# Another order for all engine queues, a coefficient with its own semaphore, and no decay copies, in a cross-attention and FFN kernel

### Which function is being tuned?

```python
# x, ctx: (4, 1024, 512); 4 heads of 128; q = layernorm(x), k = v = ctx
gate_input = concat([q, k, v]);  igate = gate_input @ ig_kernel + ig_bias;  fgate = ...
log_D = cumsum-difference of log_sigmoid(fgate) + igate, causal
D = exp(log_D - max(log_D));  C = (q k^T / sqrt(128)) * D
normalizer = max(abs(C.sum(-1)), exp(-max_log_D))
h = (C / (normalizer + 1e-6)) @ v
x = x + headwise_layernorm(h) * outnorm_weight
# BitLinear: activations rounded to 8 bits by their row maximum, weights to -1, 0, 1 by their mean
y = layernorm(x)
x = x + bitlinear(silu(bitlinear(y, w_gate)) * bitlinear(y, w_up), w_down)   # 512 -> 2048 -> 512
```

### What was edited?

The call lists of the DMA queue, TensorE, ScalarE, VectorE and GpSimd stand in another order, and so do the buffer lists that go with them. `keep_decay` goes: `fade_state` reads the decay out of `bc`, and the load of the next `bc` waits for it. `x1_scale` writes `xs` ahead of `cgu`, and `cgu` gets a semaphore that the first `silu` of a tile waits for. `h_scale` writes `hs` ahead of `dq`. In the opening, quarters 0 and 1 of the up weights are rounded by VectorE and not by GpSimd, and `keep_warm` runs 130 pairs of matmuls and not 139. GpSimd's `residual` and `x1_rstd` of a group's first tile, with VectorE's `x1_stats` of it, go to the end of the iteration before.

```diff
 spread_rows (DMA queue):
                     sp.wait_ge(qw_ready, ct_ready_at)
+                    sp.sem_inc(sp_turn, 1)
+                    sp.wait_ge(st_faded, ct_ready_at)
 silu (ScalarE):
+                if j == 0:
+                    act.wait_ge(cgu_ready, g * 4 + (b + 1))
 x1_scale (VectorE):
+                dve.wait_ge(dve_seq, s)
+                V.tensor_scalar(xs[:, b:b + 1], q2[:, 2:3], -127.0, r2[:, 0:1], ALU.mult, ALU.mult).then_inc(xs_ready, 1)
                 if live(silus_at):
                     dve.wait_ge(silu_done, silus_at)
-                V.tensor_scalar(cgu[:, b, :], mw127[:, 0:2], q2[:, 1:2], None, ALU.mult)
-                dve.wait_ge(dve_seq, s)
-                V.tensor_scalar(xs[:, b:b + 1], q2[:, 2:3], -127.0, r2[:, 0:1], ALU.mult, ALU.mult).then_inc(xs_ready, 1)
+                V.tensor_scalar(cgu[:, b, :], mw127[:, 0:2], q2[:, 1:2], None, ALU.mult).then_inc(cgu_ready, 1)
 fade_state (GpSimd):
-                G.tensor_tensor(state[:, r, :], state[:, r, :], decay[:, r].broadcast_to([P, NH, VW]),
+                G.tensor_tensor(state[:, r, :], state[:, r, :], bc[:, r, 1, P - 1].broadcast_to([P, NH, VW]),
                                 ALU.mult).then_inc(st_faded, 1)
 iteration (VectorE), from its middle:
-                keep_decay(now, 0)
                 x1_stats(former, 3, slot_former)
-                decay_argument(now, 0)
                 multiply(former, 1, 0)
                 x1_scale(former, 3)
-                result(oldest, 3, slot_oldest)
                 multiply(former, 1, 1)
-                keep_decay(now, 1)
-                x_stats(coming, 2, slot_coming)
                 convert_h(former, 0)
                 multiply(former, 1, 2)
                 state_update(former, 3)
+                decay_argument(now, 0)
+                keep_floor(now)
                 decay_argument(now, 1)
                 multiply(former, 1, 3)
                 weigh(now, 0)
+                weigh(now, 1)
+                x_stats(coming, 2, slot_coming)
+                result(oldest, 3, slot_oldest)
                 h_max(former, 1)
-                weigh(now, 1)
                 h_scale(former, 1)
...
                 state_update(now, 0)
-                h_scale(former, 2)
+                x1_stats(now, 0, slot_now)
+                multiply(former, 3, 0)
                 weigh(now, 3)
 iteration (GpSimd), its end:
                 weigh_q(now, 1)
-                fade_state(former, 3)
                 x_rstd(coming, 1)
                 x_rstd(coming, 2)
                 weigh_q(now, 2)
-                fade_state(now, 0)
+                weigh_keys(now, 0)
+                weigh_keys(now, 1)
                 head_scale(now, 0)
                 x_rstd(coming, 3)
-                weigh_keys(now, 0)
-                weigh_keys(now, 1)
+                fade_state(now, 0)
                 weigh_q(now, 3)
+                residual(now, 0, slot_now)
+                x1_rstd(now, 0)
 opening (VectorE):
                 weigh(0, 1)
+                weight_round(1, 1)
                 state_update(0, 0)
+                weight_round(1, 0)
 opening (GpSimd):
-                weight_round(1, 1)
...
-                weight_round(1, 0)
```

More of the change, by code:

```diff
@@ L63 @@
     ("q0", 2), ("q1", 2), ("q2", 2), ("q3", 2), ("gates", 2), ("xq0", 1), ("rows", 2), ("xq1", 1),
[1 row of a table removed]
[1 row of a table added]
 ]
 TP_ORDER = [
-    ("q0", 1), ("q1", 1), ("q2", 1), ("q3", 1), ("gates", 1), ("xq0", 0), ("rows", 1), ("xq1", 0),
-    ("xq2", 0), ("xq3", 0)
+    ("xq3", -1), ("q0", 1), ("q1", 1), ("q2", 1), ("q3", 1), ("gates", 1), ("xq0", 0), ("rows", 1),
+    ("xq1", 0), ("xq2", 0)
 ]
 CLOSING_TP = [
-    ("xq0", 7), ("xq1", 7), ("xq2", 7), ("xq3", 7)
+    ("xq3", 6), ("xq0", 7), ("xq1", 7), ("xq2", 7), ("xq3", 7)
 ]
@@ L448, in iteration @@
                 load_x(coming, 0)
+                load_k(coming)
                 turn_h(oldest, 2)
-                load_k(coming)
+                load_x(coming, 1)
                 store(oldest, 0)
                 load_v(now, 0)
+                spread_rows(now, 0)
                 store(oldest, 1)
-                load_x(coming, 1)
+                turn_h(oldest, 3)
+                load_x(coming, 2)
+                spread_rows(now, 1)
+                spread_rows(now, 2)
+                spread_rows(now, 3)
+                turn_h(former, 0)
+                store(oldest, 2)
                 load_v(now, 1)
                 load_v(now, 2)
[L457 to L461, removed]
-                store(oldest, 3)
[L463 to L467, removed]
+                load_v(now, 3)
+                load_x(coming, 3)
+                store(oldest, 3)
                 turn_h(former, 1)
@@ L488, in opening @@
-                spread_rows(0, 1)
+                load_quarter(1, 3)
                 load_v(0, 0)
                 load_x(1, 2)
-                load_k(1)
+                spread_rows(0, 1)
+                spread_rows(0, 2)
+                spread_rows(0, 3)
+                load_v(0, 1)
+                load_quarter(2, 0)
+                load_v(0, 2)
                 load_x(1, 3)
-                spread_rows(0, 2)
                 load_x(2, 0)
-                load_v(0, 1)
-                load_v(0, 2)
@@ L497, in opening @@
[L497 to L500, removed]
                 load_quarter(2, 1)
                 load_quarter(2, 2)
+                load_quarter(2, 3)
+                load_k(1)
+                load_v(0, 3)
+                load_v(1, 0)
+                load_x(2, 1)
+                load_v(1, 1)
                 load_x(2, 2)
-                load_quarter(2, 3)
-                load_v(1, 0)
-                load_x(2, 3)
@@ L522, in closing @@
                 load_v(7, 0)
                 store(5, 1)
+                spread_rows(7, 0)
+                spread_rows(7, 1)
+                spread_rows(7, 2)
+                turn_h(5, 3)
                 load_v(7, 1)
+                spread_rows(7, 3)
                 load_v(7, 2)
-                spread_rows(7, 0)
-                turn_h(5, 3)
-                spread_rows(7, 1)
+                turn_h(6, 0)
                 store(5, 2)
                 store(5, 3)
+                turn_h(6, 1)
@@ L790, in iteration @@
                 transpose_xq(now, 2)
-                gate_up(now, 1, 2)
-                transpose_xq(now, 3)
             def opening():
-                keep_warm(14)
+                keep_warm(18)
                 transpose_xn(0, 0)
-                keep_warm(10)
+                keep_warm(4)
                 transpose_xn(0, 1)
-                keep_warm(1)
                 score(0, 0)
-                keep_warm(1)
+                transpose_xn(0, 2)
                 score(0, 1)
-                transpose_xn(0, 2)
-                keep_warm(1)
+                keep_warm(2)
                 transpose_xn(0, 3)
@@ L1139, in iteration @@
                 x_norm(coming, 0, slot_coming)
+                round_h(former, 0, 0)
+                silu(former, 1, 1)
+                round_x(former, 2)
+                x1_less_mean(former, 3, slot_former)
+                round_h(former, 0, 1)
+                copy_xqT(former, 2)
+                round_x(former, 3)
+                silu(former, 1, 2)
+                copy_xqT(former, 3)
+                x_norm(coming, 1, slot_coming)
                 silu(former, 1, 3)
-                x_norm(coming, 1, slot_coming)
                 copy_qT(coming, 0)
@@ L1155, in iteration @@
                 abs_sums(now, 0)
+                copy_qT(coming, 2)
+                silu(former, 2, 2)
                 use_exp()
                 exp_decay(now, 2)
-                copy_qT(coming, 2)
+                exp_decay(now, 3)
+                norm_heads(now, 0)
                 use_silu()
-                silu(former, 2, 2)
-                norm_heads(now, 0)
+                silu(former, 2, 3)
+                copy_scores(coming, 2)
                 x_norm(coming, 3, slot_coming)
[L1163 to L1167, removed]
                 silu(former, 3, 0)
                 copy_qT(coming, 3)
-                copy_scores(coming, 3)
                 round_h(former, 2, 0)
                 silu(former, 3, 1)
-                abs_sums(now, 1)
                 round_h(former, 2, 1)
-                x1_less_mean(now, 0, slot_now)
-                round_x(now, 0)
+                copy_scores(coming, 3)
                 silu(former, 3, 2)
-                norm_heads(now, 1)
-                silu(former, 3, 3)
                 use_exp()
                 exp_soft(coming)
+                abs_sums(now, 1)
                 log_soft(coming)
+                x1_less_mean(now, 0, slot_now)
+                use_silu()
+                silu(former, 3, 3)
+                norm_heads(now, 1)
+                round_x(now, 0)
                 copy_xqT(now, 0)
                 abs_sums(now, 2)
-                use_silu()
                 silu(now, 0, 0)
```

(165 more changed lines are left out.)

441 lines of the change are left out of this document (201 added, 240 removed), and 2 rows, old and new, of the table OPENING_TP.

### Where does the old version spend its time?

The page is one execution under the profiler, slowest core; times in us unless marked ns, Lnnn a source line. Parts: engine busy times, 40 slices in busy tenths (PEclk is TensorE's granted clock), DMA queues, the critical chain, the costliest instruction groups (busy, mean ns, idle before and its releaser), DMA issues.

```text
span 630.0 us, 12242 instructions
## 1 busy us (share of the span) xinstructions
PE 556.9 (88%) x3332; PEld 354.2 (56%) x3332; DVE 490.5 (78%) x1366; ACT 473.6 (75%) x746; POOL 321.6 (51%) x515
## 2 busy tenths in 40 slices
PE   8885686979899998999999999999999999999985
PEld 8775554555546655655546655655556564455432
DVE  2256786876898789978998789878998789988872
ACT  3768677585979778896889688986889688876731
POOL 4077772444673566474563566375655466345200
PEclk9989898998999999999999999999999999999998
DMA  8988202520754256520763265522663044423224
GB/s 325 379 284 302 101 2 94 175 52 1 214 147 128 51 132 195 158 50 17 217 145 104 50 181 153 150 50 42 214 163 92 6 119 121 129 48 87 69 50 116
DMA packets 100768, 80.53 MB, mean 128 GB/s; under 512 B 69248, under 2 KB 85760, under 8 KB 98176
## 3 DMA queue, kind: packets, MB, share of 16 engines
q1 hardware_dynamic: 100160, 79.71, 43.8%
q10 hardware_dynamic: 576, 0.44, 0.3%
HBM read 54.84 MB, written 8.52 MB: 101 GB/s over the span
## 4 chain that ended last, share of the span: by engine, by line
PE 32%; DVE 27%; ACT 15%; issue 13%; POOL 9%; DMA 2%; DVEq 1%; SPq 1%; ACTq 1%; POOLq 0%
PE GU L717 12%; PE ACC L732 6%; DVE st_b L1597 3%; PE AT L681 3%; DVE amax L1688 3%; ACT work L1067 3%; DVE FF L1669 2%; DVE q L1641 2%; PE AT L664 2%; ACT xqT L1121 2%; POOL pb L2160 2%; PE AT L610 2%; PE AT L607 2%; DVE state L1613 2%; DVE CT L1571 2%
## 5 line engine op out<-in xcount | busy, mean ns | idle before, releaser
L717 PE MATMUL GU<-WQ,xqT 128*128 128x512 bf16 x1024 | 237.8, 381 | 11.1 <-DVE FF L1669 9.4
L717 PEld LDWEIGHTS GU<-WQ,xqT 128*128 128x128 bf16 x1024 | 98.1, 98 | 123.8 <-DVE FF L1669 16.1
L732 PE MATMUL ACC<-WQ,FF 128*128 128x512 bf16 x512 | 117.1, 382 | 5.8 <-DMA FF<-FF 5.7
L1099 ACT ACTIVATE FF<-GU,cgu 128x512 f32<-128x512 f32 x128 | 86.4, 685 | 17.6 <-PE GU L717 17.2
L1669 DVE TENSOR_TENSOR FF<-FF,GU 128x512 f32<-128x512 f32 x128 | 86.4, 681 | 16.3 <-ACT FF L1099 10.6
L732 PEld LDWEIGHTS ACC<-WQ,FF 128*128 128x128 bf16 x512 | 50.0, 98 | 63.8 <-DMA FF<-FF 7.5
L1107 ACT ACTIVATE FF<-FF,hs 128x1024 int16<-128x1024 f32 x64 | 72.4, 1148 | 10.6 <-DVE hs L1700 8.3
L1067 ACT ACTIVATE work<-AT,pb 128x128 f32<-128x128 f32 x128 | 48.1, 457 | 20.6 <-POOL pb L2163 20.6
L664 PE MATMUL AT<-vext,CT 128*128 128x129 f32 x256 | 51.2, 291 | 12.6 <-DVEq L1618 5.5
L2125 POOL TENSOR_TENSOR qw<-qT,bc 128x512 f32<-128x512 f32 x28 | 36.0, 1284 | 45.4 <-DMA bc<-gate_rows 45.0
L664 PEld LDWEIGHTS AT<-vext,CT 128*128 128x128 f32 x256 | 39.9, 199 | 17.8 <-DVE CT L1584 5.0
(11 more groups left out here) (118 smaller groups left out, 1046.0 us busy)
## 6 DMA issues: line engine op xcount, KB each, us to landing
bc<-gate_rows SPq DMA_DIRECT2D x32, 512.0 KB, 4.4
xin<-in_x SPq DMA_DIRECT2D x32, 256.0 KB, 5.2
kT<-in_ctx_t SPq DMA_DIRECT2D x8, 1024.0 KB, 6.8
vext<-in_ctx SPq DMA_DIRECT2D x32, 256.0 KB, 5.4
out<-FF SPq DMA_DIRECT2D x32, 256.0 KB, 4.4
WQ<-in_w_gate SPq DMA_DIRECT2D x4, 1024.0 KB, 13.1
FF<-in_w_up SPq DMA_DIRECT2D x4, 1024.0 KB, 20.8
WQ<-in_w_down SPq DMA_DIRECT2D x2, 1024.0 KB, 11.8
```

The lines of the kernel that those rows point to most:

```text
L717: last = nc.tensor.matmul(dst, xqT[:, b, P * k:P * (k + 1)], w[:, k, 512 * j:512 * (j + 1)], start=(k == 0), stop=(k == KC - 1))
L732: last = nc.tensor.matmul(ACC[:, :], hT[:, b % 2, P * k:P * (k + 1)], WD[:, 4 * place(2, k // 4) + k % 4, :], start=(k == 0), stop=(k == J ...
L1099: nc.scalar.activation(sg[:, j % 2, :], GU[:, 2 * (j % 2), :], ACT.Silu, scale=cgu[:, b, 0:1]).then_inc(silu_done, 1)
```

### How fast was the old version?

| | before |
|---|---|
| median of 3 runs | 631.89 us (630.95 to 632.34) |
| profiled execution: own time, span | 631.78 us, 630.0 us |
| TensorE matmul busy | 556.9 us (88%) |
| VectorE busy | 490.5 us (78%) |
| ScalarE busy | 473.6 us (75%) |
| GpSimd busy | 321.6 us (51%) |
| DMA read and written | 54.84 MB, 8.52 MB |
| mean granted TensorE clock | 0.986 of full speed |

### Did it help?

Run time went down by 3.5%.

| | before | changed |
|---|---|---|
| median, this measurement | 632.12 us (630.95 to 636.48, 4 runs) | 611.25 us (610.98 to 612.03, 4 runs) |
| ratio to before | 1 | 0.9649 (95% interval 0.9609 to 0.9689) |
| span of the profiled execution | 630.0 us | 609.2 us |

What follows compares the result with a forecast made beforehand. The prediction took TensorE to be close to the bound where most of the change acts, with VectorE only part of the path. It summed 4 + 2 + 1 = 7 us off 631.89, so 625 us, range 615 to 634 us.

Steps and rivals of the forecast that it cites:

- TensorE near its bound in the loop: Loop: TensorE's matmuls are busy 65.06 of 70 us, so another order could win at most some 25 us in five iterations.
- VectorE's small work, 4 us: On VectorE, decay copies and waits in cgu writes go, up to 19 us; a quarter is counted, 4 us.
- The loop's order, 2 us for the keys on GpSimd: GpSimd's key products move ahead of the power, so the state step can start earlier: 0.4 us an iteration, 2 us.
- The opening, 1 us: In the opening GpSimd gives up two rounding passes, counted as 1 us of gain.
- The way to the other side: Loop: the first residual ending GpSimd's list delays the next row statistics 1.4 us in each of five iterations: 639 us.

### Why was the prediction right about the side and wrong about the size?

The forecast was 625 us, 7 us of gain, in 615 to 634 us; measured were 611.25 us, ratio 0.9649 (0.9609 to 0.9689). The side was right, two of the three terms of the sum were much too small, and the main cause in the loop was not in it: a pair of ScalarE's table loads is gone from each iteration, in an order of the lists in which this pays. With that pair put back at its old place, together with the `exp_decay` that it served, the changed kernel took 620.79 us, so 9.5 of the 20.9 us hang on it. Another 4.5 us hang on two roundings of weights that moved from GpSimd to VectorE in the opening. Some 7 us of the opening were not traced to single calls.

**TensorE near its bound in the loop: right.** Its 65 us of matmuls in 70 us were said to leave at most 25 us over five iterations. The loop's period, from the first numerators of one group to those of the next, fell from 69.68 to 67.60 us, about 10 us over five, and TensorE's listed matmul waits fell from about 18.8 to 12.1 us in four periods, with a granted clock of 1.00 in both.

**VectorE's small work, 4 us: near in size, by a guessed share.** With every rewritten call (xs, the factor with which ScalarE rounds a tile, written ahead of the coefficient cgu; no decay copies) but the old order the kernel took 629.78 us for 632.53 us, ratio 0.9958 (0.9933 to 0.9983). That is 2.8 us, and the loop's period stayed at 69.70 us: in the old loop this work was not what TensorE waited for. Of the up to 19 us that were to go, 15.2 us went in the changed kernel, as cgu still takes 326 ns a write. That cgu stood behind GpSimd, which the forecast called probable, fits the trace of the kernel before, where each of the 17 long writes of cgu ends with a pass of GpSimd.

**The loop's order, 2 us for the keys on GpSimd: the step that failed first.** The keys did move ahead of the power, but the state step behind them was not waiting for them: from the first numerators to the first state step TensorE took 12.73 us before and 12.34 us after, nearly all of it other matmuls. TensorE's waits at the state steps before, 2.9 us in four periods, were all put down to ScalarE (us in total, times, longest):

```profile
PE AT L681 <- ACT work L1067: 2.1, 4, 0.6
PE AT L681 <- ACT gate_parts L1005: 0.8, 4, 0.2
```

What the forecast left out of its sum stands in ScalarE's list. The new order runs two `exp_decay` calls under one table and so saves a pair of loads of 1.28 us each in every iteration. This and the rest of the new order only pay together:

- with the pair joined in the old order, the kernel took 631.58 us, ratio 0.9983 (0.9953 to 1.0013), period 69.54 us. ScalarE was busy 10.4 us less in four periods and waited as much longer, 9.1 us of it for TensorE and 2.0 us for VectorE; it still waited 17.3 us for xs and 11.2 us for `weigh`;
- with the new order and the pair put back at its old place, the kernel took 620.79 us, ratio 0.983 (0.9763 to 0.9896), period 69.53 us. VectorE held ScalarE up much less (3.5 us for xs in four periods), but TensorE had two new waits for ScalarE, 6.3 us in all, beside the second load of the pair;
- with both the period is 67.60 us.

So the main cause of the loop's 2.08 us a period is the joined `exp_decay` together with the new order; either alone gives 0.15 us at most. What in the new order it needs is argued and not shown: there ScalarE's waits for xs fell from 16.1 to 3.4 us in four periods, and its wait of 10.4 us for `weigh` is gone from the list, so the old loop looks like one with two limits of nearly the same length, ScalarE's list and VectorE's deliveries. Which of the moved calls of VectorE, GpSimd and TensorE are needed was not tried one by one, and the joined calls were not run with the rewritten calls in the old order.

The Trainium skill, "ScalarE: Activation LUTs", section "What ACT_TABLE_LOAD costs", gives about 1283 ns for a load; the traces agree, with a mean of 1283 ns. It counts a whole switch at about 2.66 us; the traces differ, with 1.31 us from the end of the call ahead of a load to the start of the call behind it (median of the switches, before and after). The same page of the Trainium skill, section "Table sets: the hidden batching unit", says: "Batch activation calls by set, not by function." The runs agree only where ScalarE is what is waited for: the same joining was worth 9.5 us in the new order and nothing measurable in the old.

**The opening, 1 us: mis-sized by a factor of twelve.** The first numerators of group 2 start at 186.29 us in place of 198.24 us. About 3 us of it are the two quarters that VectorE rounds: with them back on GpSimd the kernel took 615.78 us, 4.5 us more, and group 2 came at 189.41 us. The forecast saw that GpSimd gave up two passes and did not follow what stood behind them in its list, the statistics that lead to xs. The rewritten calls are worth 1.8 us up to there, measured in the old order. Two other candidates fell: gates that come 1.7 us later cost 0.4 us in the end, and a third `weigh` that comes late again costs 0.8 us by the median, both about as small as the spread of the runs. The remaining 7 us or so were not put down to single calls, and their cause stays open. The pair of table loads that the opening has less, and the new order of the DMA queue, were not tried alone. The nine pairs of unused matmuls (`keep_warm`) that are gone are an unlikely cause: in the kernel before, each run of them behind the first numerators ends in a wait of TensorE of 0.4 to 3.2 us for other work.

**The way to the other side did not come.** The first residual at the end of GpSimd's list was to hold up the next row statistics by 1.4 us an iteration. In the changed kernel GpSimd comes to these statistics early and itself waits 1.4 us for VectorE there in each period (the wait in brackets):

```profile
271.87 0.19 POOL L2075 TENSOR_SCALAR va<-mv_a 128x1 f32<-128x1 f32 x1 [1.38 <-DVE mv_a L1464]
```

### What carries over to other kernels?

When a change reorders the lists of all engines, count first what the new lists hold fewer of: a table load at each switch between `exp` and `silu` is a fixed price, 1.28 us here, that no duration in the rows of the moved calls shows. Two changes to a loop that several engines share can pay only together, as here, where each alone gave at most 0.15 us a period and both gave 2.08 us; then an experiment with only one of them shows nothing, and the test is the square of both, each with and without the other. In a warm-up part, an event that comes earlier is worth only what is left of it at the next group, so follow the lead from stage to stage before it is counted.

### What did the runs show of the hardware?

TensorE's clock fell behind a wait in the middle of the loop. With an extra pair of table loads in ScalarE's list ahead of `norm_heads`, TensorE waited 1.78 us, and the eight matmuls of `gate_up` that followed took 3.40 us where eight take 1.89 us at the full clock; the granted clock of the 7.3 us behind the wait was 0.77, so part of them ran at 1.2 and not 2.4 GHz. In the loop of the kernel before, whose longest matmul wait was 1.0 us, it was 1.00. This is the kernel with the extra pair (start, us; the wait in brackets):

```profile
268.89 0.50 PE L607 MATMUL AT<-qT,kT 128*128 128x136 f32 x2 [1.78 <-ACT work L1062]
270.99 3.40 PE L719 MATMUL GU<-WQ,xqT 128*128 128x512 bf16 x8
```

So 2.6 us of loads cost 3.2 us a period.

A product of VectorE with two operands in SBUF can stand still behind a pass of GpSimd. In the opening of the changed kernel one `weigh` takes 2.23 us, where the other 31 take 0.67 to 0.69 us, while GpSimd rounds a quarter of the weights. VectorE:

```profile
36.98 2.23 DVE L1569 TENSOR_TENSOR CT<-CT,scores 128x512 f32<-128x512 f32 x1 [0.77 <-ACT CT L1039]
```

and GpSimd:

```profile
36.70 1.97 POOL L2185 TENSOR_SCALAR WQ<-WQ,w_factor 128x2048 int16<-128x2048 f32 x1
```

GpSimd ends at 38.67 us, and VectorE 0.54 us later, a little less than the 0.67 us of the quickest `weigh`. The Trainium skill, "SBUF — State Buffer", section "SBUF: two separate sides", calls the port pair that the two share an exclusive lock for which the other engine fully blocks; these two rows agree with it.

Even a write of 128x2 by VectorE can be held. In the kernel before, 17 of the 32 writes of cgu took over 0.7 us, and each of them ended 0.02 to 0.03 us behind a pass of GpSimd over a whole tile or a quarter of the weights; the other 15 took 0.21 to 0.23 us. One of the 17, and the pass of GpSimd beside it:

```profile
324.67 0.80 DVE L1653 TENSOR_SCALAR cgu<-mw,q 128x2 f32<-128x2 f32 x1
324.40 1.04 POOL L2175 TENSOR_TENSOR state<-state,decay 128x516 f32<-128x516 f32 x1
```

The write of dq, 128x1, never took over 0.20 us, though 16 of its 32 lay wholly inside such a pass.
